# First batch's taps and silus by halves of the tokens, and the first shared pass's gate and up products within the last mixer batch

### Which function is being tuned?

```python
def layer(x):
    x = x + mixer(layernorm(x))
    return x + ffn(layernorm(x))

def mixer(u):                                  # W_in: 256 -> 1288, W_out: 512 -> 256
    z, xBC, dt_raw = split(u @ W_in.T)         # 512, 768, 8
    xconv = conv_b + sum(xpad[:, w:w + L] * conv_w[:, w] for w in range(4))
    x, B, C = split(silu(xconv))               # 512, 128, 128
    dt = softplus(dt_raw + dt_bias)
    y = selective_scan(x * dt, -exp(A_log) * dt, B, C) + x * D
    yg = y * silu(z)
    return yg * rsqrt(mean(yg * yg) + EPS) * norm_w @ W_out.T

def ffn(x):                                    # 8 experts, top 2, 2 shared; 640 inner
    scores = sigmoid(x @ w_router.T)
    w, i = top_k(scores, 2); w = w / sum(w)
    out = sum over the two chosen experts of w * (silu(x @ wg.T) * (x @ wu.T)) @ wd.T
    for j in range(2):                         # shared experts, over all tokens
        out += (silu(x @ sg[j].T) * (x @ su[j].T)) @ sd[j].T
    return out
```

### What was edited?

Front of batch 0: the three taps on VectorE and the silus on ScalarE are done for the first 256 tokens ahead of the mixer and for the last 256 within its step c = 0. The z products of chunks 2 and 3 go behind the first segments; the exp, log and sums go further forward. W_in is laid out so that the part without z is one contiguous stretch, and TensorE's idle products ahead of the first projection are 20 instead of 6.

Last batch: the shared weights' first three pieces are split in steps c = 0, 1 and 2, and the first pass's five slices of gate and up products, with `hidden` and `gated`, stand in steps 3 to 6. The `down` products of that pass come after the drain. The routing and the weight splits of the routed experts move one pass on, and their order of loading changes. Buffers are laid out anew (unused fill buffers among them), and the first slices use other accumulator banks.

```diff
-IDLE = (16, 6)
+IDLE = (16, 20)
...
+        def gate_bank(par, q, i):
+            return bank[i % 2] if not isinstance(q, int) or par + q else (bank[0], SEG)[i % 2]
+        def up_bank(par, q, i):
+            return bank[2 + i % 2] if not isinstance(q, int) or par + q else (bank[1], GBB)[i % 2]
+        EARLY = {3: (0,), 4: (1, 2), 5: (3,), 6: (4,)}
...
# ScalarE
+            def half_silu(half):
+                lo = half * SEQ // 2
+                for m in range(CF):
+                    act.wait_ge((half_step, conv_step)[half], 6 * (m // 2) + 5 + m % 2)
+                    part = xcs[0][:, m, lo:lo + SEQ // 2]
+                    act.activation(part, part, ACT.Silu).then_inc((half_ready, xc_ready)[half], 1)
...
             def mixer(b, more):
...
+                    if not more:
+                        for i in EARLY.get(c, ()):
+                            hidden(0, 0, i, True)
+                        if c < PIECES - 1:
...
+                            split_shared(0, c)
+                    if b == 0 and c == 0:
+                        front_z(0, 2)
+                        front_z(0, 3)
                     if more and c == 0:
                         front_turned(b + 1)
+                    if b == 0 and c == 0:
+                        half_silu(1)
...
+            front_exp(0)
             front_feature(0, 0)
             front_feature(0, 1)
-            front_exp(0)
+            front_log(0)
             for m in range(2, CF):
                 front_feature(0, m)
-            front_log(0)
-            for z in range(CH):
-                front_z(0, z)
             front_cs_high(0)
             front_sums(0)
-            front_silu(0, 0, CF)
+            front_z(0, 0)
+            front_z(0, 1)
+            half_silu(0)
...
# VectorE
+            def half_taps(half, m2):
+                lo = half * SEQ // 2
+                step = (half_step, conv_step)[half]
+                for j, w in enumerate(range(TAPS - 2, -1, -1)):
+                    for i in range(2):
+                        m = 2 * m2 + i
...
+                        part = xcs[0][:, m, lo:lo + SEQ // 2]
+                        dve.scalar_tensor_tensor(part, xp[:, m, w + lo:w + lo + SEQ // 2], conv_w(m, w), part,
+                                                 ALU.mult, ALU.add).then_inc(step, 1)
...
             def mixer(b, more):
...
+                    if not more:
+                        if 0 < c < PIECES:
+                            split_low(0, c - 1)
+                        for i in EARLY.get(c, ()):
+                            gated(0, 0, i)
+                    if b == 0 and c == 0:
+                        half_taps(1, 0)
                     if more and c == 0:
                         front_low(b + 1)
+                    if b == 0 and c == 0:
+                        half_taps(1, 1)
+                        half_taps(1, 2)
...
-            front_taps(0, 0)
             front_dt_log(0)
-            front_taps(0, 1)
+            half_taps(0, 0)
             front_dt(0)
-            front_taps(0, 2)
+            half_taps(0, 1)
             front_segments(0)
             front_sums(0)
+            half_taps(0, 2)
             x_dt(0, 0)
...
# TensorE
             def mixer(b, more):
...
+                    if not more:
+                        for i in EARLY.get(c, ()):
+                            gate_up(0, 0, i)
...
-            pe.wait_ge(wz_split, 2)
-            for z in range(CH):
-                front_z(0, z)
             pe.wait_ge(const_ready, 5)
             front_sums(0)
+            pe.wait_ge(wz_split, 2)
+            front_z(0, 0)
+            front_z(0, 1)
             pe.wait_ge(diag_ready, 4)
             segments(0, 0, 0)
             turn_x(0, 0)
             products(0, 0)
             segments(0, 0, 1)
+            front_z(0, 2)
+            front_z(0, 3)
...
-            shared(0, 0, None)
-            shared(0, 1, (0, 0), routing=True)
-            with pe.Fori(2, CH) as q:
-                shared(0, q, (0, q - 1))
+            gate_up(0, 1, 0)
...
+            for i in range(IT):
+                down(0, 0, i)
...
+            gate_up(0, 1, 1)
+            for i in range(IT - 1):
+                down(0, 1, i)
+                if i + 2 < IT:
+                    gate_up(0, 1, i + 2)
+            shared(0, 2, (0, 1), routing=True)
+            shared(0, 3, (0, 2))
```

More of the change, by code:

```diff
@@ L22 @@
 DIN = 2 * DI + 2 * NS + HEADS
+REST = KT * (DIN - DI)
 NE, NSH, INTER = 8, 2, 640
@@ L82, in mb @@
             return mamba.enter_context(nc.sbuf_tensor(name, shape, dt))
-        w_in_s = mb("w_in_s", [P, KT, DIN])
+        w_in_s = mb("w_in_s", [P, KT * DIN])
+        w_rest, w_z = w_in_s[:, 0:REST].rearrange("p (k n) -> p k n", k=KT), w_in_s[:, REST:].rearrange("p (k n) -> p k n", k=KT)
         w_out_s = mb("w_out_s", [P, XT, DM])
@@ L106, in program @@
         neg_a = mb("neg_a", [P, CH * HEADS])
[L107 to L111, removed]
         st1 = mb("st1", [P, CH, 6])
@@ L115, in program @@
         rstd1 = mb("rstd1", [P, CH])
+        w_dt = mb("w_dt", [P, KT, 2 * HEADS], F32R)
+        cstot = mb("cstot", [P, 2 * CH * HEADS])
+        ecstot = mb("ecstot", [P, 2 * CH * HEADS])
+        gb = mb("gb", [P, 2 * P])
+        ms = mb("ms", [P, CH])
+        var_y = mb("var_y", [P, CH])
+        rstd_y = mb("rstd_y", [P, CH])
+        mb("fill_a", [P, 110])
+        winh = mb("winh", [P, KT, DIN], F32R)
+        wouth = mb("wouth", [P, XT, DM], F32R)
+        mb("fill_b", [P, 240])
+        winl = mb("winl", [P, KT, DIN], F32R)
+        woutl = mb("woutl", [P, XT, DM], F32R)
+        xc1 = mb("xc1", [P, CF, SEQ])
         xn = mb("xn", [P, CH, DM])
@@ L118, in program @@
         xtl = mb("xtl", [P, KT, SEQ], F32R)
-        xp = mb("xp", [P, CF, TAPS - 1 + SEQ])
-        xcs = [mb(f"xc{i}", [P, CF, SEQ]) for i in range(2)]
         zs = mb("zs", [P, CH, DI])
@@ L147, in program @@
         x2f = mb("x2f", [P, KT, P])
+        xp = mb("xp", [P, CF, TAPS - 1 + SEQ])
+        xcs = [mb("xc0", [P, CF, SEQ]), xc1]
         mamba.close()
@@ L211, in shared_piece @@
             return w[:, 0:GU].rearrange("p (a n) -> p a n", n=INTER)[:, :, slice(*(t * P for t in SHARED_PIECES[i]))]
[L213 to L217, removed]
+        ORDER = (4, 5, 1, 6, 7, 0, 2, 3)
+        PAIR = (2, 0, 1, 2, 0, 2, 0, 3)
+        STORED = (0, 1, 3, 4)
+        SPLITS = (((), (), (), (0,)), ((1,), (2,), (3,), ()), ((4, 5), (6, 7), (8, 9), (10, 11)),
+                  ((12, 13), (14,), (15, 16), (17,)), ((18, 19), (), (20,), (21,)), ((22,), (23,), (24, 25), (26, 27)))
         def part(j, i):
@@ L236, in program @@
             sem(n) for n in ("y_ps", "y1_ready", "y2_ready", "yg_ready", "ms_ready", "vary_ready", "rstdy_ready", "ygt_ps", "ygh_ready", "ygl_ready", "attn_ps"))
+        half_step, half_ready = sem("half_step"), sem("half_ready")
         w_z_loaded, wz_split = sem("w_z_loaded"), sem("wz_split")
@@ L294, in ahead @@
             return (b + 1, 0) if more and c + 1 == CH else None
+        def gate_bank(par, q, i):
+            return bank[i % 2] if not isinstance(q, int) or par + q else (bank[0], SEG)[i % 2]
+        def up_bank(par, q, i):
+            return bank[2 + i % 2] if not isinstance(q, int) or par + q else (bank[1], GBB)[i % 2]
+        n_is_first = lambda n: isinstance(n, int) and n == 0
+        EARLY = {3: (0,), 4: (1, 2), 5: (3,), 6: (4,)}
         res_dram = lambda d: d[0:TILES * P, :].rearrange("(t p) d -> p t d", p=P)
@@ L349, in _ @@
             saved(0)
+            load_whole(3)
+            sp_.wait_ge(down_step, CH * IT)
             load_whole(2)
             save(1, 0, 4)
-            sp_.wait_ge(down_step, CH * IT)
-            load_whole(3)
             saved(1)
@@ L357, in _ @@
             sp_.dma_start(tags[:], slot_tag.rearrange("(p s) o -> p s o", p=P)).then_inc(ring_loaded, 16)
-            save(2, 0, 4)
-            saved(2)
+            save(3, 0, 4)
+            saved(3)
             load_whole(5)
@@ L474, in _ @@
             pool.wait_ge(lg_ready, TILES)
+            for i in range(2):
+                pool.wait_ge(xn2_saved[i], 16 * TILES // 2)
             pool.memset(restart[:, :, 1:], 1.0).then_inc(numbers_ready, 1)
@@ L521, in _ @@
             act.wait_ge(w_in_loaded, 16)
-            act.activation(winh[:, :, DI:], w_in_s[:, :, DI:], ACT.Copy).then_inc(win_split, 1)
-            act.activation(w_dt[:, :, 0:HEADS], w_in_s[:, :, DIN - HEADS:], ACT.Copy).then_inc(win_split, 1)
+            act.activation(winh[:, :, DI:], w_rest, ACT.Copy).then_inc(win_split, 1)
+            act.activation(w_dt[:, :, 0:HEADS], w_rest[:, :, DIN - DI - HEADS:], ACT.Copy).then_inc(win_split, 1)
             def front_turned(b):
@@ L615, in router_logits, with hidden, split_shared @@
                 act.activation(logits[:, tile(n), :], POST[:, 0:NE], ACT.Copy).then_inc(lg_ready, 1)
+            def hidden(par, q, i, first=False):
+                n = (par * CH + q) * IT + i
```

(146 more changed lines are left out.)

22 lines of the change are left out of this document (8 added, 14 removed).

### What did one profiled run look like?

One profiled execution on the slowest core, in us unless ns is written; L12 is line 12 of the kernel. 1 busy time (PEld: TensorE's weight loads), 2 busy tenths in 40 slices (PEclk: granted clock), 3 DMA queues, 4 the chain that ended last, 5 costly groups with the idle time before them and its releaser, 6 DMA issues.

```text
span 685.4 us, 12691 instructions
## 1 busy us (share of the span) xinstructions
PE 635.5 (93%) x3888; PEld 551.8 (81%) x3889; DVE 417.0 (61%) x844; ACT 327.4 (48%) x691; POOL 228.0 (33%) x243
## 2 busy tenths in 40 slices
PE   7878989998999869998999999989999999999992
PEld 6667878877877757787888888789999999999992
DVE  4867788888877747777757765553344434344440
ACT  4654673684494325235445454454344444434441
POOL 2015246236316420017830000133254353435431
PEclk9889999999999968999999999999999999999997
DMA  7020000000000008003399770522734546643321
GB/s 241 1 96 20 9 9 18 8 9 15 10 0 17 15 24 348 0 1 117 123 377 410 293 257 31 161 39 46 260 48 130 185 93 218 189 132 54 46 27 20
DMA packets 23107, 70.23 MB, mean 102 GB/s; under 512 B 4032, under 2 KB 15296, under 8 KB 21280
## 3 DMA queue, kind: packets, MB, share of 16 engines
q1 hardware_dynamic: 14560, 59.53, 22.9%
q0 software_dynamic: 8512, 10.26, 9.1%
HBM read 44.54 MB, written 25.24 MB: 102 GB/s over the span
## 4 chain that ended last, share of the span: by engine, by line
PE 62%; DVE 8%; ACT 3%; issue 2%; DMA 1%; POOL 0%; POOLq 0%; DVEq 0%; ACTq 0%
PE bank L1301 17%; PE bank L1303 17%; PE bank L1302 17%; PE bank L1635 3%; PE bank L1419 2%; DVE gate L1050 1%; DVE hl L1052 1%; ACT hh L701 1%; PE bank L1609 1%; PE bank L1459 1%; PE bank L1402 1%; PE bank L1410 1%; DVE res L1059 1%; DMA out_dram<-ry,slot_rows 1%; PE bank L1394 1%
## 5 line engine op out<-in xcount | busy, mean ns | idle before, releaser
L503 POOL DMA_INDIRECT out_dram<-ry,slot_rows x39 | 61.8, 1584 | 109.7 <-ACT ry L766 78.0
L1301 PE MATMUL bank<-ring,xsh 128*128 x234 | 86.6, 370 | 2.0 <-DVE xsl L1246 1.8
L1303 PE MATMUL bank<-ring,xsl 128*128 x234 | 83.0, 355 | 0.0
L1302 PE MATMUL bank<-ring,xsh 128*128 x234 | 82.8, 354 | 0.0
L750 ACT ACTIVATE rg<-bank 128x256 f32<-128x256 f32 (+1 forms) x117 | 40.9, 350 | 78.6 <-PE bank L1303 76.7
L1260 DVE TENSOR_TENSOR rh<-rg,bank 128x256 f32<-128x256 f32 (+1 forms) x117 | 44.0, 376 | 54.8 <-ACT rg L750 54.8
L493 POOL DMA_INDIRECT pair<-xn_d,slot_token x39 | 38.3, 981 | 116.8 <-PE bank L1609 68.7
L1301 PE MATMUL bank<-x2h,ring 128*128 (+1 forms) x160 | 64.0, 400 | 1.9 <-DVE ring L1186 1.7
L1250 DVE TENSOR_TENSOR rhl<-bank,rhh 128x512 fp32r<-128x512 f32 x39 | 27.0, 691 | 61.5 <-ACT rhh L755 61.5
L1302 PE MATMUL bank<-x2l,ring 128*128 (+1 forms) x160 | 63.4, 396 | 0.0
L1303 PE MATMUL bank<-x2h,ring 128*128 (+1 forms) x160 | 63.3, 396 | 0.0
(11 more groups left out here) (252 smaller groups left out, 1701.3 us busy)
## 6 DMA issues: line engine op xcount, KB each, us to landing
whole<-experts_dram SPq DMA_DIRECT2D x8, 1920.0 KB, 9.1
split_d<-ring SPq DMA_DIRECT2D x16, 960.0 KB, 7.9
ring<-split_d SPq DMA_DIRECT2D x4, 3840.0 KB, 12.1
ahead_of<-experts_dram SPq DMA_DIRECT2D x2, 1920.0 KB, 9.5
xn_d<-xn SPq DMA_DIRECT2D x16, 128.0 KB, 1.7
out_dram<-res SPq DMA_DIRECT2D x4, 512.0 KB, 9.5
res<-u_dram SPq DMA_DIRECT2D x1, 1536.0 KB, 9.6
w_in_s<-w_in_dram SPq DMA_DIRECT2D x1, 776.0 KB, 7.3
```

Source lines behind the costliest of these rows:

```text
L503: pool.indirect_dma_start(out_d, bass.IndirectOffsetOnAxis(ap=slot_rows[:, n:n + 1], axis=0), ry[:, n % 2, :], None, bounds_check=(TILES + ...
L1301: pe.matmul(out, ah, bh, start=start, stop=False)
L1302: pe.matmul(out, ah, bl, start=False, stop=False)
L1303: return pe.matmul(out, al, bh, start=False, stop=stop)
```

### How long did it take before?

| what | value |
| --- | --- |
| time, median of 3 | 688.95 us (687.26 to 690.24) |
| profiled execution, its own time | 687.1 us |
| span of that execution in the profile | 685.4 us |
| TensorE (PE) busy | 635.5 us, 93% of the span |
| VectorE (DVE) busy | 417.0 us, 61% |
| ScalarE (ACT) busy | 327.4 us, 48% |
| GpSimd (POOL) busy | 228.0 us, 33% |
| mean granted TensorE clock | 0.971 |

### What happened to the run time?

Change in run time: +0.66%.

The changed kernel takes 693.39 us (median of 5, 692.38 to 694.25) against 688.95 us before: a ratio of 1.0066, 95% interval 1.0037 to 1.0095. It is slower by 0.7%. The profiled execution after took 693.39 us, with a span of 691.6 us; before, the span was 685.4 us.

What follows compares the result with a forecast made beforehand. TensorE is over 90% busy nearly everywhere, so time can only be won where it idles or runs at a low clock. 689 less 4 us (front) and 9 us (back) gives 676 us, range 668 to 685.

Steps and rivals of the forecast that it cites:

- About 6.5 us earlier, of which 2.5 us return: Front, first batch: earlier mixer start, partly given back as VectorE is loaded in the first mixer steps; net 4 us.
- 6 to 7 us of taps: Front: by halves, this much of 13.4 us of VectorE taps leaves the path to the first chunk.
- 2.4 us of idle products: Front: 14 further idle products let about twelve feature products run near 0.23 us instead of 0.43 us.
- net 9 us: Back, last batch's drain: at most 7.25 + 3.4 + 2.4 = 13 us won, 4 us taken back.
- The clock's two terms: Back: drain's own 10.75 us at full clock, 3.4 us; first twelve gate and up products at full speed, 2.4 us.
- The third: Back: the first shared pass's gate and up products fill TensorE's 7.25 us idle in the drain.
- 4 us of new waits: Back: taken off since the drain's chain waits behind each slice and ScalarE waits for VectorE's product between slices.
- The weight splits sit in idle time.: Earlier steps: the weight splits placed there fall in idle time of ScalarE and VectorE.
- The way to slower that was named: Slices stretch the drain by 13.8 us, 7 us of second-half taps delay the first mixer step: 693 us; slower 0.06.

### Why was the prediction wrong?

The forecast was 676 us, 13 us faster; the kernel is 4.4 us slower, 693.4 against 689.0 us. **The main cause is the first batch's second half.** Its taps were moved from ahead of the mixer into the mixer's first step, where VectorE works on them for 10 us (47.25 to 57.2 us, a split of 1.27 us included) in front of the product that frees the bank for the next chunk's state. With the taps and silus whole again and all else as changed, the kernel took 682.2 us, 11.2 us less than the changed one. With that half's taps only 8 tokens wide it took 681.8 us.

- **"About 6.5 us earlier, of which 2.5 us return": the step that failed.** This was the forecast for the front: by halves of the taps the mixer starts 6.5 us earlier and its first steps give 2.5 us back. A scan is the product of one chunk's scores with its inputs, and the mixer has 16 of them. Scan 1 came 3.8 us earlier, and then 12.9 us were lost by scan 3 (80.29 instead of 71.26 us, 9.0 us late). The forecast's terms, 6 to 7 us of taps and 2.4 us of idle products, add up to more than the 6.5 us, which were set without a sum. Even these were too high, for two reasons. The taps were over-priced: 18 at the row's mean of 745 ns were put at 13.4 us, but that row has 11.5 us of busy time for 17, as neighbours overlap; all 18 took 12.3 us before, and by halves 7.5 us of taps still stood ahead of the mixer, so 4.8 us left and not 6 to 7. And the two z products that were moved behind the segments still stand in front of scan 1 in TensorE's order (35.74 to 40.06 us, mostly at half clock). The 2.5 us were too low by five times, again for two reasons.
- **First reason: a full engine has no room for work that is deferred.** VectorE was already busy 14.3 of the 20 us from 40 to 60 us before the change, and 8.85 us of taps came into that stretch, more than the 4.8 us that had left. Work moved from ahead of the mixer to ahead of scan 2 stays on the same engine's path. Even with most of the second half's taps left out, the kernel gained only 0.4 us on whole taps.
- **Second reason, not priced at all: the waits let TensorE's clock fall.** TensorE waited 2.9 us for ScalarE's silu of the moved z products and 4.2 us for VectorE; behind the second wait the granted clock was 0.50 from 60 to 70 us, and from scan 2 to scan 3 the kernel took 20.5 us instead of 14.2 us. With 12 + 23 idle products in the two waits, and the waits' ends where they were, the clock stayed at 1.00 and that stretch took 14.3 us; scan 3 came 7.0 us earlier, at 73.28 us, and the kernel took 689.4 us. So in the traces 7 of the 9 us lost at the front are the clock, and about 2 us the late start itself. The wait of 2.9 us alone need not do it: with whole taps it is there too, and the clock stayed at 1.00. The Trainium skill, "TensorE: Matmul & The Clock Gate", section "HAM oscillation — how this bites in real kernels", tells of just this: gaps between bursts of products bring the clock down, and the next burst runs cold; the traces agree, with 0.43 us between starts instead of 0.23 us. The prediction had used the clock as a gain in two places and had not asked where the change would make new gaps.
- **The idle products ahead of the first projection.** They held the clock at 1.00 from 10 to 20 us as forecast, but their 2.4 us are not seen at scan 1: with whole taps and all else as changed it came at 46.41 us, against 46.10 us before. Three traces with the front as before have it at 44.45 to 48.08 us, so a smaller gain could be hidden.
- **The back, "net 9 us": a gain, for half of the reason given.** The forecast was that the first shared pass's products, put into the steps after the last chunk (the drain), fill TensorE's waits there and hold its clock. With the taps whole, the rest of the change is worth 6.4 us (682.2 against 688.6 us; ratio 0.9892, interval 0.9844 to 0.9941); in the changed kernel's trace the stretch from scan 16 to the first pass of the second shared expert is 5.75 us shorter. The clock's two terms, 3.4 + 2.4 = 5.8 us, were about right. The third, the drain's 7.25 us of waits filled with work, less 4 us of new waits, would be 3.25 us and came to 1.2 us: from scan 16 on TensorE waited 7.7 us there before and 6.5 us after, since each slice put its own chain through ScalarE and VectorE in front of the next tile's. The kernel before with nothing but idle products in those waits took 682.96 us, 5.7 us less than without (ratio 0.9924, interval 0.9906 to 0.9943); its trace is 4.0 us shorter over the stretch named. So most of what the back wins is the clock.
- **"The weight splits sit in idle time."** Those of the shared weights, moved into the last batch's steps, did: scan 3 to scan 16 took 167.4 us after and 167.3 us before.
- **What was given back later.** 2.9 us in the traces, from the first pass of the second shared expert to the end. About 1 us is a new wait of TensorE ahead of the first routed tile, 0.94 us, behind two of VectorE's weight splits that now stand in the last shared slices. Another is 0.78 us at 381 us, behind VectorE's sum over a finished pass. What makes up the rest was not tested.
- **The way to slower that was named** gave 693 us, near the 693.4 us measured, and priced the second-half taps "in full" at 7 us. But it rested on a drain stretched by its full 13.8 us as well, while the back became shorter, and it left out the clock. That its figure agrees is luck; slower had got a chance of 0.06.

### What carries over to other kernels?

Before work is deferred on an engine, add up that engine's busy time up to the next point that waits for it; if it has no room there, the start moves forward and the next step back by as much. Add up as well what the cut pieces cost: here the same taps took 16.3 us by halves and 12.3 us whole. Price each new wait of TensorE twice, once for itself and once for the products that may run at half clock behind it: here a delay of 2 to 3 us cost 9. And where idle products alone bring most of a gain, it is the clock that was won, and the rearrangement has to be judged by what it adds to that.

### What did the hardware show?

The first six of the second half's taps took 4.02 us, the next twelve 4.82 us, so 0.67 and 0.40 us each for the same shape (a run of six was 2.46 us ahead of the mixer, 0.41 each). Two GpSimd operations of 2.02 and 1.22 us ran beside the first six, and none beside the others. The Trainium skill, "SBUF — State Buffer", section "Who interferes with whom", says that a VectorE instruction with two SBUF inputs and a GpSimd instruction that reads SBUF exclude each other on a shared read interface; the trace agrees, with 4.02 - 2.46 = 1.6 us lost. With the taps only 8 tokens wide, six beside the same two GpSimd operations took 2.55 us and the next twelve, beside none, 1.73 us.

The time of a tap did not fall in step with its width. In runs beside no GpSimd operation one took 0.68 us at 512 tokens, 0.41 us at 256 and 0.14 us at 8, so two halves cost 0.14 us more than one whole.

A wait does not always bring the clock down. The same 2.87 us wait of TensorE in the mixer's first step was followed by half clock in the changed kernel (1.83 us for two state products) and by full clock with whole taps (1.02 us for the same). And a 2.0 us wait, in the pass where the routing ends, was followed by a fall in four of the eight traces and by none in the other four. The first window is of the changed kernel, the second of the one with 24 + 45 idle products at the front:

```profile
320.00:345.00 25.00, 22.96 (x123) 19.61 (x122) 18.29 (x44) 11.59 (x18) 13.54 (x14) 0.93 0.21 80
```

```profile
320.00:345.00 25.00, 22.97 (x135) 19.75 (x134) 19.24 (x42) 12.46 (x19) 14.34 (x14) 1.00 0.22 82
```

The busy time is the same to 0.01 us, the clock 0.93 and 1.00. From scan 16 to the first pass of the second shared expert the two needed 109.19 and 107.32 us, so differences of one or two microseconds between two single traces of such kernels can be the clock alone.

An idle product of two 128 x 128 blocks of four-byte floats shows as two records of TensorE, and 24 of them, 48 records, took 5.4 us from 45.83 to 51.19 us. That is 0.22 us each, so a fill sized by the time of one record is twice too long.
